# Exponentials head by head on ScalarE, with another order on VectorE and GpSimd and a TensorE program without a loop

## The diff under test

ScalarE computes each head's exponential with an instruction of its own (64 columns): the negated maximum is the bias, and the sum of the row comes from its accumulator. GpSimd's subtraction and VectorE's sum are gone, and the exponentials go to a buffer of their own, `ex`. VectorE takes each maximum right behind its scores, and the maximum of absolute values later; the second layer norm of both tiles is moved. GpSimd's and the store queue's orders are changed accordingly. TensorE's steps are all written out, with no loop; the other engines keep theirs.

```diff
-            def pipeline(eng, body, loop_to=NQ - 1):
+            def pipeline(eng, body, loop_to=NQ - 1, loop_from=3):
...
-                steps(eng, step, -1, 3, loop_to, NQ + 1, 4)
+                steps(eng, step, -1, loop_from, loop_to, NQ + 1, 4)
...
                     def body(a, b, c, d):
+                        if d is not None:
+                            root(d, 0)
                         if a is not None:
-                            if not a.before(3):
-                                pool.wait_ge(root2, (a + -3).value(2, 1))
-                            if not a.before(1):
+                            if d is not None:
+                                pool.wait_ge(root2, d.value(2, 1))
+                            elif not a.before(1):
                                 pool.wait_ge(root1, a.value(1))
                             batch_norm(a, 0)
-                        if c is not None:
-                            shift(c, 0)
-                        if a is not None and not a.before(1):
-                            batch_norm(a, 1)
                         if d is not None:
                             if a is not None:
-                                pool.wait_ge(bn_applied, a.value(8, 8))
+                                pool.wait_ge(bn_applied, a.value(8, 4))
                             root(d, 1)
-                        if c is not None:
-                            shift(c, 1)
                         if a is not None:
+                            if not a.before(1):
+                                if d is not None:
+                                    pool.wait_ge(root2, d.value(2, 2))
+                                batch_norm(a, 1)
+                            pool.wait_ge(bn_applied, a.value(8, 8))
                             pool.wait_ge(var1, a.value(1, 1))
                             nc.gpsimd.tensor_tensor(rs1, ve1, minus_half[:, 0:2], ALU.pow).then_inc(root1, 1)
-                        if c is not None:
-                            root(c, 0)
...
-                    def exponential(c, t):
-                        act.wait_ge(shifted, c.value(2, t + 1))
-                        nc.scalar.activation(sc[:, t, :, :], sc[:, t, :, :], ACT.Exp).then_inc(exp_done, 1)
+                    def exponential(c, t, heads):
+
+                        act.wait_ge(max_done, c.value(2, t + 1))
+                        if not c.before(1):
+                            act.wait_ge(tot_inv, c.value(2, t - 1))
+                            act.wait_ge(pT_done, c.value(2, t - 1))
+                        for h in heads:
+                            ins = nc.scalar.activation(ex[:, t, h, :], sc[:, t, h, :], ACT.Exp, bias=minus_max[:, t, h:h + 1],
+                                                       accum_out=tot[:, t, h:h + 1])
+                        ins.then_inc(exp_done, 1)
...
                         if c is not None:
-                            exponential(c, 0)
+                            for n in range(4):
+                                exponential(c, 0, quarter[n])
+                        for c_ in range(C):
+                            if b is not None:
+                                q_out(b, c_)
+                            if c is not None:
+                                exponential(c, 1, quarter[c_])
                         if b is not None:
-                            for c_ in range(C):
-                                q_out(b, c_)
                             k_out(b, 0)
                             k_out(b, 1)
                         if c is not None:
                             probs_out(c, 0)
-                            exponential(c, 1)
...
-                        nc.vector.tensor_reduce(mx[:, t, :], sc[:, t, :, :], AX.X, ALU.max).then_inc(max_done, 1)
+                        nc.vector.tensor_reduce(minus_max[:, t, :], sc[:, t, :, :], AX.X, ALU.max, negate=True).then_inc(max_done, 1)
...
-                        nc.vector.tensor_reduce(tot[:, t, :], sc[:, t, :, :], AX.X, ALU.add).then_inc(tot_done, 1)
...
                             add_bias(c, 0)
+                            maxima(c, 0)
                         if b is not None:
                             transposed_low(b, 0)
                             transposed_low(b, 1)
-                        if c is not None:
-                            maxima(c, 0)
                         if d is not None:
                             second_residual(d, 1)
                         if c is not None:
                             add_bias(c, 1)
-                            totals(c, 0)
+                            maxima(c, 1)
+                            nonzero(c, 0)
+                            inverses(c, 0)
                             scale_probs(c, 0)
-                            maxima(c, 1)
-                        if d is not None:
-                            second_norm(d, 1)
+                            nonzero(c, 1)
                         if a is not None:
                             first_layer(a, 0)
                         if c is not None:
-                            totals(c, 1)
+                            inverses(c, 1)
                             scale_probs(c, 1)
-                            o_transposed_low(c, 0)
                         if a is not None:
                             first_layer(a, 1)
                             first_variance(a)
+                        if d is not None:
+                            second_norm(d, 0)
+                            second_norm(d, 1)
+                        if c is not None:
+                            o_transposed_low(c, 0)
+                        if a is not None:
                             first_norm(a)
                         if c is not None:
                             o_transposed_low(c, 1)
                             second_residual(c, 0)
-                            second_norm(c, 0)
...
-                    pipeline(pe, body)
+                    pipeline(pe, body, NQ - 1, NQ - 1)
```

More of the change, by code:

```diff
@@ L719, in graph_layers @@
             sc = part(2, H, N)
+            ex = part(2, H, N)
             pT = part(H // 2, P)
@@ L723, in graph_layers @@
             adj2 = part(2, N)
-            mx = part(2, H)
+            minus_max = part(2, H)
             amx = part(2, H)
@@ L771, in graph_layers @@
             root2 = sem("root2")
-            shifted = sem("shifted")
             relu_res = sem("relu_res")
@@ L783, in graph_layers @@
             absmax_done = sem("absmax_done")
-            tot_done = sem("tot_done")
             tot_inv = sem("tot_inv")
@@ L832, in body @@
                                          ).then_inc(adj_loaded, 16)
-                        if d is not None:
-                            store(d, 1)
                         if a is not None and (a.i is not None or a.k + 1 < NQ):
@@ L837, in body @@
                             load_zx(sp, a + 1)
-                        if c is not None:
-                            store(c, 0)
+                        if d is not None:
+                            store(d, 0)
+                            store(d, 1)
                     pipeline(sp, body, NQ - 5)
@@ L846, in _ @@
                 def _(pool):
[L849 to L856, removed]
                     def batch_norm(q, t):
@@ L864, in batch_norm @@
                             return
-                        if t == 1 and not q.before(2):
-                            pool.wait_ge(shifted, (q + -2).value(2, 1))
                         for k, op in enumerate((ALU.mult, ALU.add)):
@@ L954, in o_transposed @@
                                              ACT.Copy).then_inc(oTh_done, 1)
+                    quarter = [range(n * H // 4, (n + 1) * H // 4) for n in range(4)]
                     def body(a, b, c, d):
@@ L1032, in add_bias @@
                         if not c.before(1):
-                            dve.wait_ge(pT_done, c.value(2, t - 1))
-                            dve.wait_ge(tot_done, c.value(2, t - 1))
+                            dve.wait_ge(exp_done, c.value(8, 4 * t - 4))
+                            dve.wait_ge(absmax_done, c.value(2, t - 1))
                         nc.vector.scalar_tensor_tensor(out=sc[:, t, :, :], in0=psS.rearrange("p (h m) -> p h m", m=N), scalar=SCALE,
@@ L1041, in maxima, with nonzero, inverses @@
                         dve.wait_ge(biased, c.value(2, t + 1))
+                        nc.vector.tensor_reduce(minus_max[:, t, :], sc[:, t, :, :], AX.X, ALU.max, negate=True).then_inc(max_done, 1)
+                    def nonzero(c, t):
                         if not c.before(1):
-                            dve.wait_ge(shifted, c.value(2, t - 1))
                             dve.wait_ge(inv_done, c.value(2, t - 1))
-                        nc.vector.tensor_reduce(mx[:, t, :], sc[:, t, :, :], AX.X, ALU.max).then_inc(max_done, 1)
                         nc.vector.tensor_reduce(amx[:, t, :], sc[:, t, :, :], AX.X, ALU.max,
```

(9 more changed lines are left out.)

## The program it belongs to

```python
q = split_heads(x @ Wq.T); k = split_heads(x @ Wk.T); v = split_heads(x @ Wv.T)
bias = (adj + adj)[:, None]
a = jnp.einsum('bhnd,bhmd->bhnm', q, k) * D ** (-0.5) + bias
row_nonzero = jnp.any(a != 0, axis=-1, keepdims=True)
a = jnp.where(row_nonzero, a, -jnp.inf)
p = jax.nn.softmax(a, axis=-1)
p = jnp.where(jnp.isnan(p), 0.0, p)
o = jnp.einsum('bhnm,bhmd->bhnd', p, v).transpose(0, 2, 1, 3).reshape(B, N, D)
x = _layernorm(x + o @ Wo.T)
```

## The kernel as it stood

| | us |
|---|---|
| median of 3 runs | 1448.05 (1445.08 to 1452.47) |
| the profiled execution's own time | 1447.2 |
| its span in the trace | 1445.4 |
| TensorE products busy | 1308.0 (90%) |
| VectorE busy | 981.7 (68%) |
| ScalarE busy | 700.0 (48%) |
| GpSimd busy | 634.8 (44%) |

### Profiler output for the unedited kernel

The page is one execution under the profiler, slowest core; times in us unless marked ns, Lnnn a source line. Parts: engine busy times, 40 slices in busy tenths (PEclk is TensorE's granted clock), DMA queues, the critical chain, the costliest instruction groups (busy, mean ns, idle before and its releaser), DMA issues. The chain is left out here.

```text
span 1445.4 us, 31277 instructions
## 1 busy us (share of the span) xinstructions
PE 1308.0 (90%) x9862; PEld 1092.2 (76%) x9863; DVE 981.7 (68%) x1679; ACT 700.0 (48%) x1519; POOL 634.8 (44%) x496
## 2 busy tenths in 40 slices
PE   6769999939999999999999899989998999999995
PEld 6758888728877777777777787878777877777783
DVE  3455555464777777777777777777777777777765
ACT  3436666634544554544444444445544455454441
POOL 0004444456545444444444555555554444444411
PEclk9989999978999999999999999999999999999996
DMA  8934344451111111111111111111111111111100
GB/s 249 298 93 95 87 93 88 91 176 58 39 47 46 54 47 48 46 46 62 59 49 54 49 46 46 47 47 46 47 46 48 49 51 46 48 46 48 45 17 30
DMA packets 69542, 98.58 MB, mean 68 GB/s; under 512 B 24128, under 2 KB 24128, under 8 KB 69440
## 3 DMA queue, kind: packets, MB, share of 16 engines
q1 hardware_dynamic: 69440, 97.04, 22.2%
HBM read 62.94 MB, written 34.08 MB: 67 GB/s over the span
## 5 line engine op out<-in xcount | busy, mean ns | idle before, releaser
L873 POOL TENSOR_TENSOR big<-big 64x512 f32<-64x512 f32 x248 | 348.7, 1406 | 92.8 <-issue 38.5
L941 ACT ACTIVATE big<-big 128x1024 f32<-128x1024 f32 x64 | 67.9, 1060 | 303.5 <-POOL big L854 303.2
L924 ACT ACTIVATE big<-ps 32x256 f32<-32x256 f32 x512 | 191.4, 374 | 36.9 <-PE ps L1139 30.8
L1139 PE MATMUL ps<-xTh,w_h 128*128 128x256 f32 x1024 | 171.0, 289 | 1.8 <-DVE xTl L1018 1.4
L1139 PE MATMUL ps<-xTl,w_h 128*128 128x256 f32 x1024 | 162.0, 280 | 0.0
L1139 PE MATMUL ps<-xTh,w_l 128*128 128x256 f32 x1024 | 161.8, 280 | 0.0
L899 POOL TENSOR_TENSOR big<-big,minus_half 128x2 f32<-128x2 f32 x32 | 22.4, 701 | 315.0 <-DVE big L1006 315.0
L1139 PEld LDWEIGHTS ps<-xTh,w_h 128*128 128x128 f32 x1024 | 138.5, 189 | 16.4 <-issue 11.9
L1168 PE MATMUL ps<-big 128*64 128x256 f32 x1024 | 126.7, 390 | 13.8 <-issue 13.5
L1139 PEld LDWEIGHTS ps<-xTl,w_h 128*128 128x128 f32 x1024 | 138.6, 189 | 0.0
L1139 PEld LDWEIGHTS ps<-xTh,w_l 128*128 128x128 f32 x1024 | 138.5, 188 | 0.0
(11 more groups left out here) (148 smaller groups left out, 2625.6 us busy)
## 6 DMA issues: line engine op xcount, KB each, us to landing
big<-in_x SPq DMA_DIRECT2D x64, 512.0 KB, 5.3
z_scratch<-zs SPq DMA_DIRECT2D x132, 128.0 KB, 2.2
big<-z_scratch SPq DMA_DIRECT2D x32, 512.0 KB, 4.2
out<-big SPq DMA_DIRECT2D x64, 256.0 KB, 2.1
z_sums<-in_expert_w SPq DMA_DIRECT2D x16, 256.0 KB, 4.3
zs<-in_adjT SPq DMA_DIRECT2D x32, 64.0 KB, 4.1
big<-in_adj SPq DMA_DIRECT2D x32, 64.0 KB, 2.0
big<-in_wqT SPq DMA_DIRECT2D x1, 1024.0 KB, 5.6
```

What stands on the lines that cost most here:

```text
L873: nc.gpsimd.tensor_tensor(zt, zt, tab[rows, k, ds(e[g], 1), :].rearrange("p a d -> p (a d)"), op).then_inc(bn_applied, 1)
L924: ins = nc.scalar.activation(kz[b.slot(2)][rows, c_, :, j * N:(j + 1) * N], ring(RING_K[c_])[rows, 0:2 * P].rearrange("p (g n) -> p g n", ...
L941: nc.scalar.activation(sc[:, t, :, :], sc[:, t, :, :], ACT.Exp).then_inc(exp_done, 1)
L1139: ins = pe.matmul(dst, lhs(c_), rhs(c_), start=(n == 0), stop=(n == 3 * C - 1))
```

## A guess before measuring

The prediction took TensorE to bound the attention stage: 1448 us less at most 68 us of its idle time (54.6 + 13.5) gives 1380, plus 8 us allowed for copy delays and tail waits gives 1388 us, range 1374 to 1435.

## Measured

The kernel now needs 3.3% less time.

The kernel after takes 1401.2 us (median of 4 runs, 1399.1 to 1406.8), and the kernel before 1450.3 us beside it. The ratio is 0.967, with a 95% interval of 0.9644 to 0.9695: faster by 3.3%. The profiled execution took 1401.0 us, its span is 1399.2 us.

What follows compares the result with a forecast made beforehand.

Steps and rivals of the forecast that it cites:

- The change removes both causes: TensorE's idle time from 330 us on: 54.6 us waiting for VectorE's scaling and 13.5 us of loop issue would both go.
- At most 54.6 + 13.5 = 68 us can go.: Upper limit on the gain: TensorE's scaling waits plus its loop-closing issue time, taking 1448 us to 1380.
- The placing of the step: Times from the scores' start: second maximum near 10 us, exponentials' end 16, scaling's end 18, transposes due 24.
- I estimate 0.28 us a head with the accumulator: ScalarE's 32 small exponentials a step: about 0.22 us each by size, 0.28 with accumulator, 9 us in place of 2.1.
- The prediction's own rule: On ScalarE, each 0.1 us more a head delays the copies wanted by the first attention product by over 2 us.
- The 8 us allowed for this wait and for the tail: Allowance of 8 us in all for copies delayed behind ScalarE's last exponentials and for waits in the tail.
- The other side: At 0.45 us a head, ScalarE's copies end some 3 us late in 32 steps: about 96 us, 1475 us; slower 0.11.

## Looking back

### Why the time fell by 49 us and not by 60

The prediction was 1388 us with a range of 1374 to 1435, 60 us below the 1448 us that it started from; 1401.2 us was measured against 1450.3. Direction, range and the wait that went were right. The operations were given credit that belongs to the order of the work, one term was mis-sized, one part of the sum was no gain of its own, and a gain that the prediction did not reckon with made up for part of the miss.

**Main cause.** In each step the softmax of the group's second tile was late. Before, TensorE waited 1.9 us in most steps for it, ahead of the transposes of its probabilities. GpSimd subtracted the maximum from that tile's scores only behind its second batch norm, 6.7 us of work that the softmax does not need; and VectorE took its maxima only behind the first tile's scaling and ended them 0.9 us ahead of that subtraction. The order of the work was the cause, not the cost of the operations, as four kernels show, all with TensorE's program written out. The old operations are GpSimd's subtraction, one exponential for a whole tile and VectorE's sum; the new ones are the exponentials head by head with bias and accumulator. The order is that of GpSimd, ScalarE and VectorE together:

| | old operations | new operations |
|---|---|---|
| old order | 1446.4 us | 1484.6 us |
| new order | 1375.9 us | 1401.2 us (the change) |

The new order gains 70.5 us with the old operations and 83.4 us with the new; the new operations cost 38.2 us in the old order and 25.3 us in the new. With the second tile's subtraction and exponential alone put back in their old places, the 1375.9 us became 1497.4 us; of these 121 us an estimated 39 are a side effect of the edit. ScalarE waited there for the subtraction, 3.77 us in the step looked at, so it is the subtraction's place on GpSimd that cost the time, and VectorE's early maxima alone do not bring the gain. Whether the new place would bring it without them was not run. The trace of the kernel before speaks against it: the maxima would have let the subtraction start 0.9 us earlier, an estimate of at most 0.9 of the 1.9 us of waiting in a step.

**"The change removes both causes"** by leaving out the subtraction (1.90 us) and the sum (1.19 us) and taking the maximum earlier, said the prediction. Leaving the two out, with the exponentials head by head that this takes, gained nothing: in the old order it gave 1484.6 us, with the second tile's 16 heads on ScalarE behind the copy of the first tile's probabilities. In the new order, leaving out the subtraction and keeping the sum gave 1372.0 us, which is not clear of the 1375.9 us with both. The earlier maximum is part of the new order and was named; the batch norm ahead of the subtraction was not.

**"At most 54.6 + 13.5 = 68 us can go."** The first part is the wait for VectorE's scaling, the second issue time where TensorE's loop closes. As a sum of waits it was near, but the second part was no gain of its own. The round through GpSimd and VectorE set the step, so the issue time was only waiting spent at another place. With the program written out and nothing else changed the kernel took 1446.4 us, ratio 0.9966 (0.9937 to 0.9994), and the waits for the scaling grew from 54.6 to 66.3 us. The trace before already had the sign: in the steps in which the loop closed there was no wait ahead of the second transposes. With the loop put back in the kernel after, 1405.4 us were measured, which can't be told from 1401.2. The two fastest kernels, 1375.9 us and 1372.0 us (the kernel after with the sum on VectorE), lie 74 and 78 us below the 1449.8 us measured beside them. That is more than the bound, as TensorE's products were also busy for 9 and 14 us less.

**The placing of the step.** From the start of the first tile's scores the prediction had the second tile's maximum near 10 us, the last exponential near 16, the scaling near 18 and its transposes due near 24. The trace has 10.3, 16.7, 18.7 and 24.8 us, the last with the 0.75 us of the new wait in it, and the first attention product, placed near 20, was due at 20.0.

**"I estimate 0.28 us a head with the accumulator" is the term that was mis-sized.** Heads start 0.333 us apart. The accumulator read is an instruction of its own (191 ns, 0.09 us of the pace). The exponential before it takes 338 ns, where the rows by size had given 0.22 us; it gives 0.24 us to the pace only because the next instruction starts before it has ended, so that the 0.22 came near by luck. The last head ended 0.7 us later than placed, and eight K copies (from PSUM, of the projected keys) and the copy of the probabilities behind it, 4.1 us, made the first attention product wait 0.7 to 0.8 us in most steps, up to 1.5 in some and 2.4 in the last, 33.0 us in all. The prediction's own rule, over 2 us of delay for 0.1 us a head, gives over 1 us a step for 0.053 us. With the sum on VectorE in place of the accumulator the heads are 0.24 us apart, that wait is 2.2 us and the kernel takes 1372.0 us.

The Trainium skill, "ScalarE: Activation LUTs", section "Rules for kernel authors", budgets about 0.3 us for an ACTIVATE with its bias from memory, and about 0.83 ns an element; for 64 columns that is an estimate of 0.35 us. The trace agrees for the duration of one (338 ns), and the pace without the accumulator is shorter, 0.24 us, since one instruction starts before the last has ended.

**The 8 us allowed for this wait and for the tail** thus fell short by about 30: beside the 33.0 us, 5.3 us lie in the last step, where TensorE has no projections to do while ScalarE works through the heads. By that the time would have been about 1418 us.

**That 1401 us came out is in part luck.** TensorE's products were put down as they were. The same 9862 products were busy for 1308.0 us before and for 1294.8 us after, with a granted clock of 0.99 and 1.00 in the pipeline's middle. These 13 us and the 32 us by which the waits from 330 us on fell (70.9 to 39.1) make 45 of the 46 us by which the span fell. How much of the 13 us is the clock was not measured by itself.

**The other side**, 0.45 us a head and 1475 us, did not come: a head is 0.333 us. The old order with these heads did cost that much, 1484.6 us, by another way: there the second tile's 16 heads, 5.3 us, stand behind the copy of the first tile's probabilities.

### What to carry to other kernels

When an engine with slack holds the busiest one back, look at what its fixed order puts ahead of the operation waited for, and move that before making operations cheaper: here the order gained 70 us, and work taken off two engines, paid with more on a third, gained nothing in either order. Idle time of the busiest engine that is put down to two causes can't be added up before it is known which round sets the step; a step in which the second wait is missing wherever the first appears says that they are one. A sum that comes with an activation for free in the program is not free on the engine if it is read out once for 64 columns.

### What the runs showed of the hardware

TensorE's granted clock went with its waits. From 400 us on it was 1.00 in the kernel with the new order and the old operations, whose TensorE hardly waits, and 0.97 to 0.98 in 100 us stretches when the second tile's subtraction and exponential were put back in their old places; the same 9862 products were busy for 1299.3 and for 1335.3 us. In the slower of the two, right after a wait of 2.80 us (the last two lines are the same products a step later, after a wait of 2.89 us):

```profile
985.90 1.19 PE L1203 MATMUL ps<-ident,big 128*128 128x128 f32 x8 [2.80 <-DVE big L1075]
986.75 2.05 PE L1151 MATMUL ps<-w_h,xTh 128*128 128x512 f32 x4
988.60 1.81 PE L1151 MATMUL ps<-w_l,xTh 128*128 128x512 f32 x4
...
1023.34 1.18 PE L1151 MATMUL ps<-w_h,xTh 128*128 128x512 f32 x4
1024.36 1.09 PE L1151 MATMUL ps<-w_l,xTh 128*128 128x512 f32 x4
```

These two groups of products took 1.7 times as long as a step later (3.86 us against 2.27), which is how most of that time at the lower of the clock's two levels, 1.2 GHz in place of 2.4, would look. So a wait of 2.8 us can cost 1.6 us more than itself. The slow products came in every second step of that kernel. In the kernel with the old order and the new operations, with a wait of 2.11 us at that place, they came in every third. In the kernel before the wait was 1.84 to 1.96 us in most steps, and they came behind none of these.

A loop closing on TensorE, with the same program, showed 2.0 to 2.9 us of issue in the kernel before and 0.6 to 1.1 us in the kernel after with the loop put back. The Trainium skill, "Runtime: NRT & Kernel Launch", section "Instruction fetch mechanics", says that a taken branch to outside the fetched pages makes the engine wait for a fetch. Both traces have idle time at the closings, as that would have it, but what made it differ isn't shown.
